# A feed-forward norm moved from its own stage into the scan stage, chunk by chunk

## The edit

The norm's block is dropped for the first feed-forward part. Its steps become methods that work on one chunk, and the scan block calls those of chunk c-1 at set state steps of chunk c, after that step's own work; those of the last chunk follow at the block's end. The transposes to rows, their store and the logits are called in the same way. All share one bank of the projection. The expert block takes the rows and the logits as given, and issues the loads of its weights at its own start. One activation table that holds both logarithm and exponential is loaded at the start of the scan.

```diff
+        class ChunkNorm:      # mean, centre, square, variance, root, norm, modulate: the steps of layernorm, one chunk each
+            def centre(self, dve, c):
+                dve.wait_ge(self.mean_ready, c + 1)
+                ...
+                dve.tensor_tensor(self.xc[:, c % self.ring, :], x[:, c * CH:(c + 1) * CH], bank(self.mean_bank(c)),
+                                  ALU.subtract).then_inc(self.centred, 1)
+            def norm(self, dve, c):
+                k = c % self.ring
+                dve.wait_ge(self.rstd_ready, c + 1)
+                dve.tensor_tensor(self.xc[:, k, :], self.xc[:, k, :], self.sq[:, k, :],
+                                  ALU.mult).then_inc(self.normed, 1)
+            ...
+        class RowsOut:        # turn, logits (PE), take_rows, take_logits (ACT), store (SP), one chunk each
+            def take_rows(self, act, c):
+                act.wait_ge(self.rows_psum, c + 1)
+                if c >= self.ring:
+                    act.wait_ge(self.rows_stored[c - self.ring], 16)
+                act.activation(self.rows[:, c % self.ring].rearrange("p t d -> p (t d)"), bank(self.rows_bank(c)),
+                               ACT.Copy).then_inc(self.rows_ready, 1)
+            ...
@@ moe
+                    if before:
+                        before["sp"](sp)
-                    for c in range(NC):
+                    for c in range(0 if given else NC):
                         sp.wait_ge(rows_ready, c + 1)
...
-                    dve.wait_ge(padded, 2)
-                    psl = PS[:, 0:NT * NE].rearrange("p (t e) -> p t e", e=NE)
+                    if given:
+                        dve.wait_ge(given.logit_ready, NC)
+                    psl = lg[:] if given else PS[:, 0:NT * NE].rearrange("p (t e) -> p t e", e=NE)
@@ scan
-                YG_AT, PROJECT_AT, X_AT, BIAS_AT = 1, 4, 6, 4
+                YG_AT, PROJECT_AT, X_AT, BIAS_AT = 1, 4, 5, 4
+                MEAN_AT, CENTRE_AT, SQUARE_AT, VAR_AT, ROOT_AT, NORM_AT, OUT_AT, TURN_AT, TAKE_AT = 7, 7, 9, 10, 12, 12, 13, 14, 15
...
+                norm = ChunkNorm("f0", 0, 3, 4, ctx, lambda c: O_BANK, lambda c: O_BANK, ring=1)
+                rows0 = RowsOut("f0", 0, ctx, norm, lambda c: O_BANK if c < NC - 1 else Y_BANK, lambda c: O_BANK, ring=1)
@@ SyncE, in the scan's loop
+                            if n == NS - 1 and c > 0:
+                                rows0.store(sp, c - 1)
+                    rows0.store(sp, NC - 1)
+                    for done in rows0.rows_stored:
+                        sp.wait_ge(done, 16)
@@ TensorE
+                    def norm_step(c, n):
+                        if n == MEAN_AT:
+                            pe.wait_ge(x_added, c + 2)
+                            norm.mean(pe, c)
+                        elif n == VAR_AT:
+                            norm.variance(pe, c)
+                        elif n == TURN_AT:
+                            rows0.turn(pe, c)
+                        elif n == TAKE_AT:
+                            pe.wait_ge(rows0.rows_ready, c + 1)
+                            rows0.logits(pe, c)
@@ ScalarE
+                    act.preload_act_table_set("natural_log_exp_and_others")
+                    def norm_step(c, n):
+                        if n == SQUARE_AT:
+                            norm.square(act, c)
+                        elif n == ROOT_AT:
+                            norm.root(act, c)
+                        elif n == OUT_AT:
+                            norm.modulate(act, c)
+                        elif n == TAKE_AT:
+                            rows0.take_rows(act, c)
+                            rows0.take_logits(act, c)
@@ VectorE
+                            if n == CENTRE_AT and follows:
+                                norm.centre(dve, c - 1)
+                            if n == NORM_AT and follows:
+                                norm.norm(dve, c - 1)
...
+                    norm.centre(dve, NC - 1)
+                    norm.norm(dve, NC - 1)
@@ between the stages
-        layernorm("f0", 0, 3, 4, beside=dict(sp=load_weights, pool=zero_tail,
-                                             pe_end=lambda pe, h_ready: logits(pe, h_ready, 0)))
...
-        moe("f0", 0, H0, 1e-20, False, 5, *weights0, s_w0, 16 * len(loads0), loads=attention_loads)
+        moe("f0", 0, H0, 1e-20, False, 5, *weights0, s_w0, 16 * len(loads0), loads=attention_loads, given=rows0,
+            before=dict(sp=load_weights, pool=zero_tail))
```

More of the change, by code:

```diff
@@ L75, in build @@
         spare = sb("spare", [P, 1])
-        sel = sb("sel", [96, 32, P], BF16)
+        sel = sb("sel", [96, NS, P], BF16)
         cvec = sb("cvec", [P, 2])
@@ L89, in build @@
                                                                NE + 3 * NT + NB + 1)))
+        lg = sb("lg", [P, NT, NE])
         before_less_one = sb("before_less_one", [P, P], BF16)
@@ L189, in _, with __init__, mean, square @@
                     also("act_end", act)
+        class ChunkNorm:
+            def __init__(self, tag, layer, shift_col, scale_col, on, mean_bank, var_bank, ring=2):
+                self.shift = mod[:, layer, shift_col:shift_col + 1]
+                self.scale = mod[:, layer, scale_col:scale_col + 1]
+                self.mean_bank, self.var_bank, self.ring = mean_bank, var_bank, ring
+                self.xc = sb(f"xc_{tag}", [P, ring, CH], on=on)
+                self.sq = sb(f"sq_{tag}", [P, ring, CH], on=on)
+                self.mean_ready = sem(f"mean_ready_{tag}")
+                self.centred = sem(f"centred_{tag}")
+                self.squared = sem(f"squared_{tag}")
+                self.var_ready = sem(f"var_ready_{tag}")
+                self.log_ready = sem(f"log_ready_{tag}")
+                self.rstd_ready = sem(f"rstd_ready_{tag}")
+                self.normed = sem(f"normed_{tag}")
+                self.h_ready = sem(f"h_ready_{tag}")
+            def mean(self, pe, c):
+                pe.matmul(bank(self.mean_bank(c)), mean_w[:], x[:, c * CH:(c + 1) * CH],
+                          start=True, stop=True).then_inc(self.mean_ready, 1)
+            def centre(self, dve, c):
+                dve.wait_ge(self.mean_ready, c + 1)
+                if c >= self.ring:
+                    dve.wait_ge(self.h_ready, c - self.ring + 1)
+                dve.tensor_tensor(self.xc[:, c % self.ring, :], x[:, c * CH:(c + 1) * CH], bank(self.mean_bank(c)),
+                                  ALU.subtract).then_inc(self.centred, 1)
+            def square(self, act, c):
+                act.wait_ge(self.centred, c + 1)
+                if c >= self.ring:
+                    act.wait_ge(self.normed, c - self.ring + 1)
+                act.activation(self.sq[:, c % self.ring, :], self.xc[:, c % self.ring, :],
+                               ACT.Square).then_inc(self.squared, 1)
+            def variance(self, pe, c):
+                pe.wait_ge(self.squared, c + 1)
+                pe.matmul(bank(self.var_bank(c)), mean_w[:], self.sq[:, c % self.ring, :],
+                          start=True, stop=True).then_inc(self.var_ready, 1)
+            def root(self, act, c):
+                s = self.sq[:, c % self.ring, :]
+                act.wait_ge(self.var_ready, c + 1)
+                act.activation(s, bank(self.var_bank(c)), ACT.Ln, bias=ln_eps[:]).then_inc(self.log_ready, 1)
+                act.wait_ge(self.log_ready, c + 1)
+                act.activation(s, s, ACT.Exp, scale=-0.5).then_inc(self.rstd_ready, 1)
+            def norm(self, dve, c):
[3 more added lines that the diff above has]
+                                  ALU.mult).then_inc(self.normed, 1)
+            def modulate(self, act, c):
+                act.wait_ge(self.normed, c + 1)
+                act.activation(h[:, c * CH:(c + 1) * CH], self.xc[:, c % self.ring, :], ACT.Identity,
+                               bias=self.shift, scale=self.scale).then_inc(self.h_ready, 1)
@@ new lines, in build, with __init__, turn, logits @@
+        class RowsOut:
+            def __init__(self, tag, layer, on, norm, rows_bank, logit_bank, ring=2):
+                self.layer, self.norm, self.ring = layer, norm, ring
+                self.rows_bank, self.logit_bank = rows_bank, logit_bank
+                self.dram = nc.dram_tensor(f"h_rows_{tag}", (T, P), F32, kind="Internal").ap()
+                self.rows = sb(f"rows_{tag}", [P, ring, TPC, P], on=on)
+                self.rows_psum = sem(f"rows_psum_{tag}")
+                self.rows_ready = sem(f"rows_ready_{tag}")
+                self.rows_stored = [sem(f"rows_stored_{tag}_{k}") for k in range(NC)]
+                self.logit_psum = sem(f"logit_psum_{tag}")
+                self.logit_ready = sem(f"logit_ready_{tag}")
+            def turn(self, pe, c):
+                pe.wait_ge(self.norm.h_ready, c + 1)
+                for t in range(TPC):
+                    mm = pe.transpose(bank(self.rows_bank(c))[:, t * P:(t + 1) * P],
```

(78 more changed lines are left out.)

## The computation

```python
h = _layernorm(x) * (1 + ca) + sa
x = x + ga * selective_scan_block(h)          # state: 256 channels x 16, a scan over the tokens
h = _layernorm(x) * (1 + cb) + sb             # the norm that is moved
logits = h @ Wg.T                             # 8 experts
w, idx = top_k(softmax(logits), 2)            # weights divided by their sum
x = x + gb * sum over the two experts of w * (W2 (silu(W1 h) * W3 h))
```

## Baseline

| quantity | before |
|---|---|
| median of three runs | 819.8 us |
| the profiled execution's own time | 816.63 us |
| its span in the profile | 814.8 us |
| PE / DVE / ACT / POOL busy, share of the span | 70% / 65% / 42% / 58% |
| granted TensorE clock, mean share of full speed | 0.861 |
| scan block | about 80 to 301.4 us of the span |
| norm block with logits | 301.7 to 320.5 us |
| routing, to the first gather | 321.4 to 340.7 us |

### Profiler output for the unedited kernel

One profiled execution on the slowest core, in us unless ns is written; L12 is line 12 of the kernel. 1 busy time (PEld: TensorE's weight loads), 2 busy tenths in 40 slices (PEclk: granted clock), 3 DMA queues, 4 the chain that ended last, 5 costly groups with the idle time before them and its releaser, 6 DMA issues. The chain is left out here.

```text
span 814.8 us, 8406 instructions
## 1 busy us (share of the span) xinstructions
PE 570.1 (70%) x2142; PEld 342.4 (42%) x2142; DVE 533.3 (65%) x875; ACT 341.1 (42%) x575; POOL 474.1 (58%) x371
## 2 busy tenths in 40 slices
PE   6680477767677776199999368996758761877772
PEld 3220122222222225167777236884234351666661
DVE  3665999999999953734443346998949536333333
ACT  5766544343444425133333264665403461222332
POOL 2155699897988960247776125774428102577770
PEclk9895789999999996589999588998887975899995
DMA  3000545323353317511111404000000010111115
GB/s 119 4 6 3 130 105 117 99 91 116 103 112 97 102 47 216 179 33 53 53 53 46 113 2 155 1 0 0 0 1 0 0 47 19 36 52 50 49 47 164
DMA packets 43974, 53.39 MB, mean 66 GB/s; under 512 B 6304, under 2 KB 28896, under 8 KB 43552
## 3 DMA queue, kind: packets, MB, share of 16 engines
q1 hardware_dynamic: 38944, 42.70, 18.8%
q0 software_dynamic: 4992, 10.23, 4.2%
HBM read 44.39 MB, written 8.52 MB: 65 GB/s over the span
## 5 line engine op out<-in xcount | busy, mean ns | idle before, releaser
L971 PE MATMUL PS<-prod,ident 128*128 128x512 f32 x256 | 135.2, 659 | 37.3 <-POOL prod L1036 32.9
L1036 POOL TENSOR_TENSOR prod<-st,cs 128x1024 f32<-128x1024 f32 x64 | 148.9, 2347 | 17.4 <-DVE st L1075 17.4
L1075 DVE TENSOR_TENSOR_SCAN st<-PS,st,db 128x512 f32<-128x512 f32 x128 | 155.3, 1261 | 0.0
L1007 ACT ACTIVATE PS<-delta,a_neg 128x512 f32<-128x512 f32 x128 | 88.0, 691 | 113.9 <-DVE st L1075 113.9
L429 POOL DMA_INDIRECT xb_f<-h_rows_f,src_f x78 | 75.5, 968 | 61.8 <-DVE src_f L524 38.6
L340 PE MATMUL PS<-expert_w,xt_f 128*128 x312 | 104.5, 460 | 0.0
L437 POOL DMA_INDIRECT y_rows_f<-ob_f,dest_f x78 | 76.9, 986 | 46.1 <-DVE ob_f L551 26.8
L971 PEld LDWEIGHTS PS<-prod,ident 128*128 128x128 f32 x256 | 50.3, 206 | 98.3 <-POOL prod L1036 51.0
L546 DVE TENSOR_TENSOR hid_f<-sg_f,PS 128x352 f32<-128x352 f32 (+1 forms) x78 | 36.8, 471 | 74.2 <-PE PS L340 59.6
L398 ACT ACTIVATE sg_f<-PS 128x352 f32<-128x352 f32 (+1 forms) x78 | 33.0, 423 | 116.6 <-PE PS L340 116.6
L340 PEld LDWEIGHTS PS<-expert_w,xt_f 128*128 128x128 f32 x312 | 56.1, 200 | 15.1 <-issue 1.6
(11 more groups left out here) (254 smaller groups left out, 1041.7 us busy)
## 6 DMA issues: line engine op xcount, KB each, us to landing
cs<-bc_rows SPq DMA_DIRECT2D x64, 256.0 KB, 3.5
bb<-bc_rows SPq DMA_DIRECT2D x20, 256.0 KB, 4.3
yb_f<-y_rows_f SPq DMA_DIRECT2D x16, 256.0 KB, 4.9
expert_w<-in_w SPq DMA_DIRECT2D x2, 1408.0 KB, 7.9
expert_w<-in_w SPq DMA_DIRECT2D x4, 512.0 KB, 9.4
h_rows_f<-rows_f SPq DMA_DIRECT2D x8, 256.0 KB, 2.5
expert_w<-in_w SPq DMA_DIRECT2D x2, 1024.0 KB, 6.0
xb_f<-h_rows_f,src_f POOLq DMA_INDIRECT x78, 2.5
```

The source lines that it names most:

```text
L971: mm = pe.matmul(bank(Y_BANK + j), ident[:], prod[:, n % RP, j, :], start=(n == 0), stop=(n == NS - 1))
L1007: act.activation(bank(DA_BANK + (n % RA) * HV + j), delta[:, j, c * CH:(c + 1) * CH], ACT.Exp, scale=a_neg[:, j, n:n + 1]).then_inc(da_rea ...
L1036: pool.tensor_tensor(prod[:, n % RP], st[:, n], cs[:, n % RC, :].unsqueeze(1).broadcast_to([P, HV, CH]), ALU.mult).then_inc(prod_ready, 1)
L1075: dve.tensor_tensor_scan(st[:, n, j, :], bank(DA_BANK + (n % RA) * HV + j), db[:, n % RB, j, :], initial=st[:, n, j, CH - 1:CH], op0=ALU.m ...
```

## Timing with the edit

Run time stayed within half a per cent, up by 0.5%.

The changed kernel took 824.44 us (median of 20 runs, 817.0 to 829.95) against 819.7 us for the kernel before (20 runs, 815.92 to 822.9). The ratio is 1.005, with a 95% interval of 1.0028 to 1.0072: slower by half a per cent, where 815.6 us and a gain were forecast. Ratios are taken over the fast runs alone: one of these 20 runs, and two of the ten of the same kernel further down, took over 1.5% longer than the fastest and count as slow.

A forecast was written before the change was run, and what follows sets the result against it. The prediction took VectorE to bound the scan, with one serial stretch after the last addition to x. A gain of 8.8 us there, less 4 us in the scan, made about 4.5 us: 815.6 us, between 811.5 and 820.

The forecast's parts named there:

- VectorE sets the pace in the scan: Scan stage: VectorE is busy 38.99 of 40 us and has no room, while the other engines have gaps.
- Two passes of about 0.69 us for each of three chunks, about 4 us of added scan: Scan of the next chunk: VectorE gains the centring and the multiplication for chunks 0 to 2, about 4 us.
- The chain behind the last addition falls from 20.3 to 11.5 us, a gain of 8.8 us: From the last addition to x to the first routing step: only one chunk's chain stays, 11.5 us for 20.3.
- Its four terms: Chain behind the last addition: modulated rows 6.5 us, transposes and copy 1.8, store landing 2.5, end of block 0.5.
- The late weights cost the gathers 0 to 2 us: After the scan: attention weights, behind later-issued expert weights, still move when the first gather is issued; cost 0 to 2 us.
- The path to the slower side: Scan: TensorE and ScalarE steps hold VectorE 2 us per chunk; late weights hold gathers 3 us; about 824 us; slower 0.13.

## Review

### Why the gain turned into a loss

**The main cause.** The norm's product on VectorE (centred x times the reciprocal deviation, 128x512 f32, both in SBUF) waits inside the scan for GpSimd's products (state times C), which also read SBUF. It took 3.87, 3.85 and 1.56 us in chunks 1 to 3, where 0.69 us each was reckoned. VectorE sets the pace of the scan, so all of it lengthens the scan (counted here from the gate of chunk 0's y to the last addition to x). With the reciprocal deviation written to PSUM and read from there, and nothing else changed, the product takes 0.66 us each time inside the scan, the scan is about 8.9 us shorter, and the kernel takes 814.04 us, 0.9927 (0.9907 to 0.9948) of the kernel before. The kernel before with an idle VectorE pass in each of chunks 1 to 3 shows the same: its scan grew by 8.3 us with both operands of the pass in SBUF, by 1.7 us with one of them in PSUM.

The Trainium skill, page "SBUF — State Buffer", section "Who interferes with whom", says that a VectorE instruction with two SBUF inputs contends with a GpSimd instruction that reads SBUF, and that one with at most one SBUF input, outside the two-port modes, does not. The traces agree: 1.55 to 3.87 us for the norm's product with two, 0.66 us with one, beside the same GpSimd products.

**"VectorE sets the pace in the scan": right.** A delay of VectorE passed through: the three idle passes with both operands in SBUF, put into the kernel before, occupied it for 8.4 us (from each one's start to the next instruction's) and lengthened the scan by 8.3 us.

**"Two passes of about 0.69 us for each of three chunks, about 4 us of added scan": here the prediction failed.** The scan grew by 12.3 us. By the starts of the instructions, 9.05 us are the product (3.79, 3.78 and 1.48) and 1.74 us the centring (0.58 three times; it reads the mean from PSUM). Another 1.09 us are two waits of VectorE for TensorE's spread of B over the partitions, each 7.0 us behind the end of a long product: ScalarE sits idle for 6.6 us until the product is done and it can modulate, TensorE for 5.5 us until it can transpose, and TensorE's further steps follow in order behind that. The rest, 0.4 us, is 0.17 us more wait at the last gate of y and slightly longer scans. A second profile of the same kernel has 9.03 us for the product and 1.74 us for the centring again, but no such wait for B; there the last gate of y waits 1.2 us longer (5.80 us where it was 4.60), behind a long product in the last chunk. The product's input was ready each time, as the prediction had it. The size of 0.69 us was taken from the old norm block, where GpSimd was idle beside the products (0.69 us each there in the mean, with the same shape and operands). With the deviation in PSUM the scan grew by 3.45 us, so the reckoning was good for passes that do not wait for GpSimd.

**"The chain behind the last addition falls from 20.3 to 11.5 us, a gain of 8.8 us": right.** Its four terms (6.5, 1.8, 2.5 and 0.5 us) add up to 11.3, not 11.5, which changes little. From the end of the last addition to the first routing step it was 12.29 us in the first profile of the changed kernel and 11.34 us in the second. Counted from the start of that addition, the stretch fell from 21.02 to 13.04 and 12.09 us, 8.0 and 8.9 us less. What sets the profiles apart is TensorE's clock, here in the windows of this stretch in the first profile, in the second, and with the deviation in PSUM (busy us of PE, PEld, DVE, ACT, POOL; granted clock as a share of full speed; DMA share; GB/s):

```profile
315.10:328.14 13.04, 6.19 (x16) 3.29 (x16) 2.13 (x3) 3.55 (x6) 0.03 (x1) 0.61 0.07 20
312.79:324.88 12.09, 5.24 (x16) 3.09 (x16) 2.13 (x3) 3.55 (x6) 0.04 (x2) 0.76 0.07 22
305.01:316.62 11.61, 4.78 (x16) 2.79 (x16) 2.13 (x4) 3.53 (x6) 0.04 (x2) 0.85 0.08 23
```

In each the clock stood at full speed first and then at half, from 317.99, 319.01 and 313.13 us on; up to there TensorE had been busy for 1.12 of 2.89, 2.25 of 6.22 and 2.89 of 8.12 us, and waited for its turns in the chain otherwise. So the product for the variance took 2.08, 1.12 and 1.12 us and the transposes 1.11, 1.11 and 0.66 us; the other engines' busy time hardly differs.

**"The late weights cost the gathers 0 to 2 us": about nothing at the start.** From the first routing step to TensorE's first transpose of gathered rows it was 25.6 us before (321.68 to 347.25) and 25.6 us after (328.14 to 353.76). From the first to the last of these transposes, over the 39 blocks, the changed kernel took 96.8 and 95.8 us in its two profiles, and 99.4 us with the deviation in PSUM; the kernel before took 95.4 us, and 97.7 and 99.4 us with an idle pass added to its scan, though its weights left as early as ever. So no loss to the late weights stands out from that spread; they were not tried alone.

**The path to the slower side.** 824 us was named for it, and 824.44 us came; the agreement is luck, for the reason given was wrong. The steps in order on TensorE and ScalarE were to hold VectorE by 2 us per chunk, and the late weights the gathers by 3 us. The steps held it by about 1.2 us in all, and only behind the long products; with those gone no such wait is left in the scan.

**The sum.** The first profile of the changed kernel gives 12.3 less 8.0, or 4.3 us lost, and the runs 1.005 of 819.7, or 4.1 us. A second comparison of the same kernel gave 1.0001 (0.9972 to 1.003), with a scan as long as in the first and 12.0 less 8.9, or 3.1 us, lost in its profile. So the loss is at most near the spread of the runs; that the forecast gain did not come is sure. With the deviation in PSUM the sum is 3.45 less 9.4, or 6.0 us gained; a ratio of 0.9927 to 820.69 us is also 6.0 us less. That is a little more than the 4.2 us that the forecast time of 815.6 us stands for (its own terms, 8.8 us less 4 us, give 4.8).

What stays open: why VectorE's product gets in after one GpSimd product in some cases, and only after two in others. The moment at which it starts doesn't tell the cases apart: the norm's six inside the scan all started 1.00 to 1.02 us before the end of GpSimd's first product, and both outcomes came.

### What to carry to other kernels

When work is moved beside another engine, its length must be taken from where it will run, not from where it ran alone: ask what the busy neighbour reads at that time. Where a VectorE pass over f32 data with two operands in SBUF meets GpSimd work that reads SBUF, try it with one operand in PSUM; here ScalarE, which made that operand anyway, simply wrote it there, and the scan became 8.9 us shorter. And this wait was counted as busy time (3.87 us for a pass of 0.69 us), so compare the length of the same instruction in two stages, rather than the idle rows.

### What the runs showed of the hardware

VectorE's wait was longer than one neighbouring instruction. Of the nine passes with both operands in SBUF inside the scan, in three profiles of two kernels (1.55, 1.56, 3.85, 3.85, 3.85 and 3.87 us in the norm; 2.12, 2.13 and 4.42 us as idle passes), five (3.85 us and more) lasted until GpSimd had finished two products back to back and stopped for want of a new state, though the second had not begun when VectorE's started. In the other four VectorE got in between the two, and GpSimd's pair took about 0.46 us longer (5.10 to 5.12 us). The same section of the Trainium skill's page "SBUF — State Buffer" says, of VectorE's two-port modes, that whoever issues first gets the shared pair for the whole instruction and the other is blocked. The passes here have two SBUF inputs, and the five show that for them the end of the instruction under way is not always the end of the wait.
